# Weight preparation and the first layer's key-value sums as one unrolled pipeline

**Trace summary.** The page is one execution under the profiler, slowest core; times in us unless marked ns, Lnnn a source line. Parts: engine busy times, 40 slices in busy tenths (PEclk is TensorE's granted clock), DMA queues, the critical chain, the costliest instruction groups (busy, mean ns, idle before and its releaser), DMA issues. The chain is left out here.

```text
span 2203.9 us, 32126 instructions
## 1 busy us (share of the span) xinstructions
PE 1994.6 (91%) x10143; PEld 848.5 (38%) x10143; DVE 957.4 (43%) x2355; ACT 1398.5 (63%) x1965; POOL 322.8 (15%) x358
## 2 busy tenths in 40 slices
PE   1797999999999995778499999999999999999998
PEld 1454555555555553344222222222222222222237
DVE  8566777788788774777403332132000000000003
ACT  1332323323323330576599999999999999999962
POOL 6110131232133032344400000001000000000000
PEclk9898999999999998999699999999999999999999
DMA  6200000000000000132401101101110000010004
GB/s 198 67 0 1 1 0 0 0 0 0 0 0 0 0 0 17 41 122 96 143 17 30 30 16 29 30 24 36 35 29 15 29 29 26 17 29 29 15 1 163
DMA packets 59205, 72.50 MB, mean 33 GB/s; under 512 B 12814, under 2 KB 50616, under 8 KB 59128
## 3 DMA queue, kind: packets, MB, share of 16 engines
q1 hardware_dynamic: 52728, 67.55, 9.7%
q10 hardware_dynamic: 5824, 2.38, 0.5%
q0 software_dynamic: 576, 1.57, 0.2%
HBM read 45.38 MB, written 26.08 MB: 32 GB/s over the span
## 5 line engine op out<-in xcount | busy, mean ns | idle before, releaser
L1544 ACT ACTIVATE s_e<-s_sc 128x1024 f32<-128x1024 f32 (+1 forms) x1056 | 980.3, 1002 | 51.2 <-PE s_sc L1575 43.5
L1575 PE MATMUL s_sc<-s_q,s_k 99*128 99x512 bf16 x2048 | 535.9, 382 | 20.2 <-DMA s_q<-softmax_shift 18.3
L1587 PE MATMUL s_ob<-s_e,s_v 128*32 128x512 f32 x4096 | 545.5, 605 | 0.1
L1575 PEld LDWEIGHTS s_sc<-s_q,s_k 99*128 99x128 bf16 x2048 | 158.4, 98 | 527.1 <-ACT s_e L1544 391.2
L1699 DVE COPY s_o<-s_ob 128x512 f32<-128x512 f32 x32 | 22.1, 692 | 671.5 <-PE s_ob L1587 671.5
L1587 PEld LDWEIGHTS s_ob<-s_e,s_v 128*32 128x32 f32 x4096 | 80.6, 108 | 217.9 <-ACT s_e L1544 130.6
L730 ACT ACTIVATE m_th<-m_mm,t_bg 128x512 f32<-128x512 f32 (+1 forms) x48 | 33.0, 687 | 143.9 <-PE m_mm L654 143.9
L720 ACT ACTIVATE m_tf<-m_mm 128x352 f32<-128x352 f32 x64 | 29.7, 464 | 129.0 <-PE m_mm L621 128.9
L645 PE MATMUL m_out<-t_wdq,m_hqT 128*128 128x256 f32 (+1 forms) x384 | 94.4, 387 | 1.1 <-ACT m_hqT L677 1.1
L660 PE MATMUL m_out<-t_wd,m_hT 128*128 128x256 f32 (+1 forms) x384 | 94.5, 388 | 0.0
L621 PE MATMUL m_mm<-t_wgq,m_xqT 128*128 128x352 f32 x256 | 90.6, 477 | 3.8 <-DVEq L846 3.8
(11 more groups left out here) (312 smaller groups left out, 2564.3 us busy)
## 6 DMA issues: line engine op xcount, KB each, us to landing
qk_parts<-p_partsT SPq DMA_DIRECT2D x48, 256.0 KB, 3.0
s_q<-qk_parts SPq DMA_DIRECT2D x192, 64.0 KB
s_k<-qk_parts SPq DMA_DIRECT2D x192, 64.0 KB
t_x<-in_L_attn_x SPq DMA_DIRECT2D x8, 512.0 KB, 3.7
xn_rows<-p_xn SPq DMA_DIRECT2D x8, 512.0 KB, 3.0
x_rows<-t_x SPq DMA_DIRECT2D x8, 512.0 KB, 2.9
t_v<-x_rows SPq DMA_DIRECT2D x8, 512.0 KB, 8.2
out<-t_v SPq DMA_DIRECT2D x16, 256.0 KB, 2.3
```

The source lines that it names most:

```text
L1544: act.activation(ex_of(s)[:, 0:n], sc[s % BANKS_][:, 0:n], ACT.Exp, scale=D ** -0.5).then_inc(S["exp_done"].sem, 1)
L1575: last = pe.matmul(sc[s % BANKS_][:, j * 512:(j + 1) * 512], ks[h][:, kt * P:(kt + 1) * P], qs[h][:, qc * 512:(qc + 1) * 512], start=True, ...
L1587: last = pe.matmul(ob[h][32 * qc:32 * qc + 32, :], vh[h][:, kt, :], ex_of(s)[:, j * 512:(j + 1) * 512], start=kt == 0, stop=kt == KT - 1)
```

**Timings so far.**

| what | before |
|---|---|
| median of 3 runs | 2207.08 us |
| the profiled execution: its time, its span | 2205.68 us, 2203.9 us |
| granted TensorE clock, mean of the span | 0.975 |
| TensorE busy over the span | 1994.6 us (91%) |
| VectorE busy over the span | 957.4 us (43%) |
| 0 to 60 us: TensorE / VectorE / ScalarE / GpSimd busy | 13.22 / 49.60 / 12.60 / 33.68 us |
| 100 to 180 us: TensorE / VectorE / ScalarE / GpSimd busy | 71.04 / 50.43 / 25.15 / 9.02 us |
| granted clock 45 to 60, 60 to 80, 80 to 180 us | 0.55, 0.74, 1.00 |

**Reference program.**

```python
xn = _layernorm(x)                                   # (x - mean) / sqrt(var + eps)
qkv = jnp.einsum('bsd,de->bse', xn, Wqkv) + bqkv
q, k, v = jnp.split(qkv, 3, axis=-1)
kp = jax.nn.elu(k) + 1.0
kv = jnp.einsum('bsd,bse->bde', kp, v)               # per batch
k_sum = jnp.sum(kp, axis=1)
...
def fp4_quant_dequant(x):                            # of w_gate, w_up, w_down (and of x, h)
    xb = x.reshape(shape[:-1] + (shape[-1] // BLOCK, BLOCK))
    scale = jnp.max(jnp.abs(xb), axis=-1, keepdims=True) / 6.0
    ...
    q = _GRID[jnp.searchsorted(_MID, jnp.abs(xb / scale))] * jnp.sign(xb) * scale
...
x = x + attention_layer(xn) + fp4_ffn(xn)            # then a second layer, with softmax attention
```

**Patch.** The two blocks become one, without a loop: 43 steps, each of which takes tile after tile through the stages at fixed lags. Every engine's order is written out by step. VectorE rounds one of 12 pieces at the end of every second step from step 6 to step 28, all three weights, and GpSimd keeps only the power. TensorE turns one of 23 groups of weight blocks (up to four to a PSUM bank, one copy each) in each of steps 14 to 36. The sums of a batch stay in PSUM over its 16 tiles; the bias of the values is added at the end, times the sum of the keys. ScalarE copies the values out of PSUM, so VectorE's bias pass is 256 columns wide and not 512. Loads of tokens and weights are interleaved on SyncE's queue; the small column loads stay at the head of ScalarE's order.

```diff
-def prepare_weights(nc, ctx, w, T):
...
+KV_LAST_LAG = 11
+ROUND_STEPS = (6, 8, 10, 12, 14, 16, 18, 20, 22, 24, 26, 28)
+TURN_FIRST = 14
...
+        rounds = []
+        for which in ("gate", "up"):
+            for m, k, rows in ((0, 2, P), (2, 2, P), (4, 1, P), (full, 1, tail)):
+                rounds.append((which, nat[which][0:rows, m:m + k, :].rearrange("p m c -> p (m c)"), rows, k * C))
...
+            for lo, hi in halves:
+                rounds.append(("down", nat["down"][:, ch, lo:hi], P, hi - lo))
...
         @blk.sync
...
+            load_x(0)
+            by_rows(T["wqkv"][:, :, C:3 * C], w["Wqkv"][:, C:3 * C], C, wkv_loaded)
+            load_row(*T["rows"][0], bias_loaded)
+            by_rows(nat["gate"], w["fp4_gate"], HF, gate_loaded)
+            load_x(1)
...
         @blk.tensor
+            def turn(t):
+                pe.wait_ge(xn_ready, t + 1)
+                after(pe, xT_copied, t - 1)
+                for ch in range(CC):
+                    last = pe.transpose(tp[t % 2][:, ch, :], xn[:, t % (2 * G), ch * P:(ch + 1) * P], T["ident"][:, :])
+                last.then_inc(turned, 1)
+
+            def project(t):
+                pe.wait_ge(xT_copied, t + 1)
+                after(pe, v_kept, t - 1)
+                for ch in range(CC):
+                    last = pe.matmul(mm[t % 2][:, :], xT[:, t % G, ch, :], T["wqkv"][:, ch, C:3 * C], start=ch == 0, stop=ch == CC - 1)
+                last.then_inc(kv_ready, 1)
+
+            def sums(t):
+                b, first, final = t // PER_BATCH, t % PER_BATCH == 0, t % PER_BATCH == PER_BATCH - 1
+                pe.wait_ge(kp_ready, t + 1)
+                pe.wait_ge(v_kept, t + 1)
+                if first:
+                    after(pe, sums_kept, b)
+                for m in range(CC):
+                    last = pe.matmul(acc[m][:, 0:C + 1], kp[:, t % G, m * P:(m + 1) * P], vb[:, t % G, :], start=first, stop=final)
+                last.then_inc(kv_summed, 1)
...
+            for step in range(NT + KV_LAST_LAG):
+                if 0 <= step - 10 < NT:
+                    sums(step - 10)
+                if step - 4 in range(NT):
+                    turn(step - 4)
+                for n in unit_at[step]:
+                    turn_weights(n)
+                if 0 <= step - 6 < NT:
+                    project(step - 6)
 
         @blk.scalar
...
             for dst, src, lo, n in T["cols"]:
...
+            act.preload_act_table(ACT.Exp)
+            for step in range(NT + KV_LAST_LAG):
+                if 0 <= step - 5 < NT:
+                    copy_turn(step - 5)
+                if 0 <= step - 7 < NT:
+                    keep_v(step - 7)
+                if 0 <= step - 8 < NT:
+                    exp(step - 8)
+                for n in unit_at[step]:
+                    copy_weights(n)
...
         @blk.vector
...
+            def stats(t):
+                if t % G == 0:
+                    dve.wait_ge(x_loaded[t // G], 16)
+                    dve.wait_ge(o.sem, o.n)
+                dve.bn_stats(st[:, t % (2 * G), :], T["x"][:, t, :]).then_inc(o.sem, o.one())
+
+            def variances(g):
+                dve.wait_ge(o.sem, o.n)
+                for t in range(g * G, (g + 1) * G):
+                    dve.bn_aggr(T["mv"][:, t, :], st[:, t % (2 * G), :]).then_inc(o.sem, o.one())
+                dve.wait_ge(o.sem, o.n)
+                after(dve, pow_ready, g - 1)
+                dve.tensor_scalar(ve[:, g % 2, :], T["mv"][:, g * G:(g + 1) * G, 1], LN_EPS, None, ALU.add).then_inc(var_ready, 1)
+
+            def normalise(t):
+                dve.wait_ge(pow_ready, t // G + 1)
+                after(dve, turned, t - 2 * G + 1)
+                dve.tensor_scalar(xn[:, t % (2 * G), :], T["x"][:, t, :], T["mv"][:, t, 0:1], T["rstd"][:, t:t + 1], ALU.subtract, ALU.mult).then_inc(xn_ready, 1)
+
+            def bias(t):
...
+                dve.wait_ge(kv_ready, t + 1)
+                after(dve, k_exp, t - G + 1)
+                dve.tensor_tensor(kb[:, t % G, :], mm[t % 2][:, 0:C], T["bkv"][:, 0:C], ALU.add).then_inc(k_biased, 1)
+
+            def finish_k(t):
+                dve.wait_ge(k_exp, t + 1)
+                after(dve, kv_summed, t - G + 1)
+                dve.scalar_tensor_tensor(kp[:, t % G, :], ek[:, t % G, :], 1.0, rk[:, t % G, :], ALU.min, ALU.add).then_inc(kp_ready, 1)
...
+            for step in range(NT + KV_LAST_LAG):
+                if 0 <= step - 7 < NT:
+                    bias(step - 7)
+                if 0 <= step - 9 < NT:
+                    finish_k(step - 9)
+                if step - 11 == PER_BATCH - 1:
+                    keep_sums(0)
+                if step < NT:
+                    stats(step)
+                    if step % G == G - 1:
+                        variances(step // G)
+                if 0 <= step - 4 < NT:
+                    normalise(step - 4)
+                if step in ROUND_STEPS:
+                    round_weights(ROUND_STEPS.index(step))
+            keep_sums(1)
```

More of the change, by code:

```diff
@@ L60, in fp4_scales @@
     eng.tensor_scalar(iv, iv, DRAW_IN, None, ALU.mult).then_inc(o.sem, o.one())
[L63 to L98, removed]
 def fp4_grid(order, eng, x, out, rows, nb, scale, inv, y, m, before_out=None):
@@ L124, in fp4_round @@
     fp4_scales(order, eng, x, rows, nb, amax, scale, inv, floor)
-    fp4_values(order, eng, x, out, rows, nb, scale, inv, y, m, before_out)
+    fp4_grid(order, eng, x, out, rows, nb, scale, inv, y, m, before_out).then_inc(order.sem, order.one())
 class Uses:
@@ L145, in before, with phase_kv @@
         return turn * self.per + n
-def prepare_weights(nc, ctx, w, T):
+KV_LAST_LAG = 11
+ROUND_STEPS = (6, 8, 10, 12, 14, 16, 18, 20, 22, 24, 26, 28)
+TURN_FIRST = 14
+def phase_kv(nc, w, T, NT):
     HF = T["HF"]
+    G = GROUP
+    NG, PER_BATCH = NT // G, NT // 2
+    full, tail = HF // P, HF % P
     with ExitStack() as c:
[L152 to L181, removed]
-        for ch in range(CC):
-            jobs.append((nat1[:, ch * P:(ch + 1) * P], T["w1l"][:, ch, :], P, P, (turn_loaded, 64)))
-            jobs.append((nat2[:, ch, :], T["w2l"][:, ch * P:(ch + 1) * P], P, P, (turn_loaded, 64)))
-        for m in range(8):
-            for ch in range(CC):
[L187 to L190, removed]
-        for ch in range(CC):
-            for m, r0, rows in blocks_of(HF):
-                jobs.append((nat["down"][:, ch, r0:r0 + rows], T["wdq"][0:rows, m, ch * P:(ch + 1) * P], P, rows, (down_rounded, ch + 1)))
@@ new lines, in phase_kv @@
+        sem = lambda name: c.enter_context(nc.semaphore("a_" + name))
+        sb = lambda n, s: c.enter_context(nc.sbuf_tensor("a_" + n, s, F32))
+        nat = {n: sb("nat_" + n, s) for n, s in (("gate", [P, 6, C]), ("up", [P, 6, C]), ("down", [P, CC, HF]), ("w1l", [P, C]), ("w2l", [P, CC, P]),
+                                               ("w1h", [P, 8, C]), ("w2h", [P, CC, 1024]))}
+        WIDE = 2 * C
+        amax, scale, inv = (sb(n, [P, WIDE // BLOCK]) for n in ("amax", "scale", "inv"))
@@ new lines, in phase_kv @@
+        qy, qm = sb("qy", [P, WIDE]), sb("qm", [P, WIDE])
+        xn, xT = sb("xn", [P, 2 * G, C]), sb("xT", [P, G, CC, P])
+        kb, ek, rk, kp = (sb(n, [P, G, C]) for n in ("kb", "ek", "rk", "kp"))
+        vb = sb("vb", [P, G, C + 1])
+        st, ve = sb("st", [P, 2 * G, 6]), sb("ve", [P, 2, G])
+        tp = [c.enter_context(nc.psum_tensor(f"a_tp{k}", [P, CC, P], F32)) for k in range(2)]
+        mm = [c.enter_context(nc.psum_tensor(f"a_mm{k}", [P, 2 * C], F32)) for k in range(2)]
+        acc = [c.enter_context(nc.psum_tensor(f"a_acc{k}", [P, 512], F32)) for k in range(CC)]
@@ new lines, in phase_kv @@
+        bank = [c.enter_context(nc.psum_tensor(f"a_wt{k}", [P, 512], F32)) for k in range(2)]
+        (var_ready, pow_ready, xn_ready, turned, xT_copied, kv_ready, k_biased, v_kept, k_exp, kp_ready, kv_summed, sums_kept) = (sem(n) for n in (
+            "var_ready", "pow_ready", "xn_ready", "turned", "xT_copied", "kv_ready", "k_biased", "v_kept", "k_exp", "kp_ready", "kv_summed", "sums_kept"))
+        x_loaded = [sem(f"x_loaded{g}") for g in range(NG)]
+        wkv_loaded, gate_loaded, up_loaded, down_loaded, bias_loaded, turn_loaded, col_loaded, loaded = (sem(n) for n in (
+            "wkv_loaded", "gate_loaded", "up_loaded", "down_loaded", "bias_loaded", "turn_loaded", "col_loaded", "loaded"))
@@ new lines, in phase_kv @@
+        rounded, weight_turned, weight_copied, dve_order, const_set, ident_zero, ident_set = (sem(n) for n in (
+            "rounded", "weight_turned", "weight_copied", "dve_order", "const_set", "ident_zero", "ident_set"))
+        rounds = []
+        for which in ("gate", "up"):
+            for m, k, rows in ((0, 2, P), (2, 2, P), (4, 1, P), (full, 1, tail)):
+                rounds.append((which, nat[which][0:rows, m:m + k, :].rearrange("p m c -> p (m c)"), rows, k * C))
+        halves = ((0, HF // 2), (HF // 2, HF))
@@ new lines, in phase_kv, with by_columns @@
```

(194 more changed lines are left out.)

171 lines of the change are left out of this document (removed).

**Forecast.** A closed VectorE-TensorE ring was taken to bound the stretch before the main loop: 53 + 57 + 47 + about 15, some 170 us, after a 20 us start, ending near 190 instead of 181.4 us; predicted 2215 us, range 2196 to 2235.

**Outcome.** About level: a run takes 0.31% more time than it did.

The changed kernel takes 2214.01 us (median of 9 runs, 2209.51 to 2214.96) where the kernel before takes 2207.08 us: a ratio of 1.0031, with a 95% interval of 1.0022 to 1.0040. It is about 7 us slower, a change of 0.3%, but all 9 runs lie above all 9 of the kernel before (2204.7 to 2208.72). The profiled execution took 2213.33 us, with a span of 2211.6 us.

A forecast was written before the change was run, and what follows sets the result against it.

The forecast's parts named there:

- The changed stretch: Code up to the main loop, ended by VectorE's last key-value sums; forecast to end near 190 us in place of 181.4.
- ring: Key-value steps: VectorE's four passes, then TensorE's transpose and product, in turn; only TensorE's sums and the rounding overlap.
- the clock: TensorE's gaps beside wide rounding pieces may lower its clock, 0.55 at 45 to 60 us before; no time given.
- the case that both engines really overlap: VectorE and TensorE overlap: TensorE's about 120 us, start 20 and tail 10 would give 2176 us; chance of faster 0.23.
- The rounding: In 12 steps the rounding is the longer: 5.33 us for 512 columns, 47 us in all without the first.
- the forecast's terms (1.7 + 5.33): VectorE's four narrow passes of a step, 1.7 us, and its rounding of a 512-column piece, 5.33 us.
- Four passes: VectorE's narrow passes in each step, about 0.42 us each: 1.7 us a step, 53 us in 31 steps.
- A group of weight transposes: On TensorE in a step: about 0.9 us more, an estimate below its 1.09 us at a low clock.
- the sum: Stretch up to the main loop: 53, 57 and 47 us plus about 15 us, some 170 us, after a 20 us start.
- the 19 such steps: Steps that have no rounding: TensorE's transpose and product, 2.3 us, with weight transposes, 57 us in all.
- the 15 us for handshakes, variances and the tail: Added to the steps of the stretch up to the main loop: about 15 us.
- the start: Before the steps: about 20 us, because ScalarE still issues its column loads first; the first rounding falls into it.

**Why the prediction was right, and where its terms were not.**

The forecast was 2215 us, slower, and the time is 2214.0 us against 2207.1. The direction and its reason hold; that the number came within 1 us is luck. The changed stretch was forecast to end near 190 us, 8 us later than before, and ends at 184.1, 2.7 us later: steps counted too long were partly made up by a clock that was left out. Then some 5 us that nobody foresaw came behind it.

- **Main cause, as forecast: the two engines wait for each other in a ring.** It was said that VectorE's bias of a step waits for TensorE's product of the step before, and that TensorE's transpose waits for the normalising behind that bias, so that a step costs both in turn. In the trace of the changed kernel a step with no rounding and no weights takes 3.66 us; in it VectorE idles for 2.25 us until TensorE's product is done, and TensorE had idled for 2.04 us until VectorE's normalising. With the transpose and all stages behind it put one step later, and no work changed, the kernel took 2168.3 us, 46 us less; two steps around a piece of 512 columns fell from 13.90 to 8.80 us. Part of the 46 is the clock, which rises too; filling TensorE's gaps alone, with the ring kept, gave 13 us (below). The other 33 us are what cutting the ring gave beyond that. So without the ring the new order gains 39 us on the kernel before, and with it, it loses 7.
- **Not TensorE's or VectorE's load.** The forecast named 2176 us for the case that both engines really overlap. That case was the right estimate of the work: with the one step of lag and all work kept the kernel took 2168.3 us.
- **The rounding was half hidden, as the ring has it.** It was said that beside VectorE's passes only a rounding, or TensorE's transpose and product, whichever is longer, counts in a step. A step with 512 columns rounded takes 6.86 us, where 7.03 follow from the forecast's terms (1.7 + 5.33). With all 53 us of rounding left out the kernel took 2177.0 us, 37 us less; some 10 of these are the low clock that the rounding brings (see below), so that about 27 us of rounding had been exposed.
- **Mis-sized: the step.** Four passes were put at 1.7 us, by their mean of 0.42 us each. But the records of such passes overlap; they start 0.34 us apart, and from the bias to the transpose it is 1.47 us (53.11 to 54.58). A group of weight transposes delays the product by 0.43 us (72.42 to 72.85), not 0.9. By the sum a step without rounding cost 4.0 us, or 4.9 with weights, before handshakes; at full clock it takes 3.66 and 4.1 us with its handshakes. Over the 19 such steps, 15 of them with weights, the sum was at least 13 us too long, and a part of the 15 us for handshakes, variances and the tail was counted on top.
- **Left out of the sum: the clock.** That gaps may lower TensorE's clock was said, but not priced. The four pieces of 512 columns left TensorE idle for 2.8 to 4.0 us, and the product behind such a gap took 3.5 to 3.8 us in place of 1.88; behind narrower pieces some products were slow as well. The granted clock was 0.78 from 60 to 80 us and 1.00 there with the gaps filled by products that nothing used; that alone brought the kernel to 2200.9 us, 13 us less, of which 10 us lie in the changed stretch (its end moved from 184.1 to 174.0 us). The page "TensorE: Matmul & The Clock Gate" of the Trainium skill, section "HAM oscillation — how this bites in real kernels", describes the same pattern, there with waits for transfers: bursts that start at the low clock because TensorE idled between them. This case's trace agrees, with 3.78 us for a product after 4.04 us of idling, here for VectorE.
- **Right by another reason: the start.** Some 20 us were forecast because ScalarE would issue column loads first. The first bias came at 19.54 us, but ScalarE was free at 9.8 us (8.54 + 1.28); its order no longer carries the four large weight loads that it had before. What held the start was the second group of tokens, which VectorE had only at 12.04 us, then TensorE's first transposes and product, to 17.5 us, and last the first rounding, until 19.3 us. With all rounding left out the first bias came at 17.59 us.
- **Not foreseen: a loss behind the change.** The changed stretch was forecast to end 8 us later, with the rest merely moved. It ends 2.7 us later; the main loop adds 1 us and the block behind it 4 us, at a lower clock in unchanged code (234.1 us before, 238.3 after). Why is open.

So removing the wall between the blocks was worth something: with one more step of lag the same work took 2168.3 us, 39 us less than before the change. The lock step of the two engines, some 33 us, and the clock that its gaps cost, some 13 us, gave all of that back and 7 us more; where the one ends and the other begins is read from these two runs, as if they simply added up.

**What to carry to other kernels.**

In a software pipeline written out by step, draw which stage of a step waits for which stage of the same step, and which of the step before: if two engines close a circle within one step, they work by turns, however idle the table makes both look. One more step of lag, with buffers that already had room for it, removed 46 us here without touching any work. Long work on one engine inside such a circle also idles the other; where that is TensorE, look for the lower clock in the steps behind it and price it (13 us here).

**What the runs showed of the hardware.**

- Useless products on TensorE made the kernel 13 us faster (2214.0 to 2200.9 us), by keeping the granted clock at 1.00 from 60 to 80 us, where it had been 0.78.
- The clock in unchanged code differed with the program ahead of it, repeatably. In the first 24 us of the block behind the main loop the granted clock was 0.77 in both traces of the kernel before and 0.69 in both of the changed one, and 1.00 and 0.96 in the 48 us after that; the block took 234.1 and 234.2 us against 238.3 twice. Why the clock rises later there was not settled. The first 24 us, before and after (columns as above):

```profile
854.70:878.70 24.00, 13.44 (x34) 6.21 (x34) 11.98 (x46) 3.82 (x10) 4.75 (x4) 0.77 0.12 38
...
858.40:882.40 24.00, 14.00 (x31) 6.67 (x32) 10.76 (x43) 3.66 (x9) 4.76 (x4) 0.69 0.12 38
```

- Before, VectorE's addition over 512 columns took 0.69 us while GpSimd was idle, and 2.05 us with GpSimd rounding beside it; in the changed kernel, with GpSimd idle, it takes 0.69 us (mean of four). By the records below, the slow one ended 0.54 us after GpSimd's instruction did (42.72 against 42.18 us). The page "SBUF — State Buffer" of the Trainium skill, section "SBUF: two separate sides", says that VectorE and GpSimd share a pair of ports which one of them holds for a whole instruction; the durations agree with it. So the move of the rounding of down to VectorE made the other pieces' passes shorter. From the trace of the kernel before:

```profile
10.12 0.69 DVE L91 TENSOR_TENSOR wq_y<-wq_y,wq_m 128x512 f32<-128x512 f32 x1
...
40.44 1.74 POOL L87 TENSOR_TENSOR wd_m<-wd_m,wd_step 128x704 f32<-128x704 f32 x1
40.67 2.05 DVE L91 TENSOR_TENSOR wq_y<-wq_y,wq_m 128x512 f32<-128x512 f32 x1
```
